# Value products one slot later and directly behind the scores, in the attention of layer 2

## The diff under test

TensorE takes the value products of a unit four slots after its scores instead of three. They stand directly behind the scores that open the slot, ahead of the v product and the first turn; before, they stood between the first turn and the qk product. The fold, ScalarE's copy of the outputs and its copy of the finished sum come one slot later. No instruction is added or removed.

```diff
@@ tensor(self, pe, on)
             if (n := self.due(slot, 0)) is not None:
                 self.tensor_score(pe, on, n, 0)
                 self.tensor_score(pe, on, n, 1)
+            if (n := self.due(slot, 4)) is not None:
+                self.tensor_times_v(pe, on, n)
             self.tensor_shared(pe, on, slot, ("v",))
             if (n := self.due(slot, 2)) is not None:
                 self.tensor_turn(pe, on, n, 0)
-            if (n := self.due(slot, 3)) is not None:
-                self.tensor_times_v(pe, on, n)
             self.tensor_shared(pe, on, slot, ("qk",))
             if (n := self.due(slot, 2)) is not None:
                 self.tensor_turn(pe, on, n, 1)
-            if (n := self.pair_end(slot, 4)) is not None:
+            if (n := self.pair_end(slot, 5)) is not None:
                 self.tensor_fold(pe, on, n)
             self.tensor_experts(pe, on, slot)
@@ scalar(self, a, on)
-            if (n := self.pair_end(slot, 3)) is not None:
+            if (n := self.pair_end(slot, 4)) is not None:
                 self.scalar_outputs(a, on, n)
-            if (n := self.pair_end(slot, 4)) is not None and n % L2_PAIRS == L2_PAIRS - 1:
+            if (n := self.pair_end(slot, 5)) is not None and n % L2_PAIRS == L2_PAIRS - 1:
                 self.scalar_mixed(a, on, n // L2_PAIRS)
```

## What the kernel has to compute

```python
q = (z @ wq @ fcq_w + fcq_b).reshape(b, n, 16, 64)
k = (z @ wk @ fck_w + fck_b).reshape(b, n, 16, 64)
v = (z @ wv @ fcv_w + fcv_b).reshape(b, n, 16, 64)
scores = jnp.einsum('bihd,bjhd->bhij', q, k) / scale
attn = jax.nn.softmax(scores, axis=-1)
out = jnp.einsum('bhij,bjhd->bihd', attn, v)
return out.reshape(b, n, 1024) @ fco_w + fco_b
```

## Where the time went without the edit

| what | us |
|---|---|
| device time of the profiled execution | 2894.1 |
| its span in the trace | 2892.3 |
| TensorE (PE) busy with matmuls in the span | 2604.8 |
| VectorE (DVE) busy | 1941.5 |
| ScalarE (ACT) busy | 1318.8 |
| first and last exponential of layer 2 (L2045) | 1328.3 and 2086.3 |
| one ScalarE copy of turned scores (L2089) | 0.60 |
| one ScalarE copy of a bank of outputs (L2110) | 0.59 |
| start of a second turn, and of the product after it | 1704.59 and 1705.02 |
| granted clock from 1400 to 2100 us, share of full speed | 1.00 |

### One profiled run, no edit

The page is one execution under the profiler, slowest core; times in us unless marked ns, Lnnn a source line. Parts: engine busy times, 40 slices in busy tenths (PEclk is TensorE's granted clock), DMA queues, the critical chain, the costliest instruction groups (busy, mean ns, idle before and its releaser), DMA issues.

```text
span 2892.3 us, 40595 instructions
## 1 busy us (share of the span) xinstructions
PE 2604.8 (90%) x14410; PEld 1696.7 (59%) x14410; DVE 1941.5 (67%) x3806; ACT 1318.8 (46%) x3421; POOL 1243.0 (43%) x1116
## 2 busy tenths in 40 slices
PE   6796799999999999979999999999987988888988
PEld 3474355555555555545556666665546877776766
DVE  5999477786877777646787777776655273656633
ACT  4564424434334344244556666664442233455433
POOL 2661367777777677734653333320001340333331
PEclk8898899999999999979999999999987786899888
DMA  4462200000000000019222222221003221212113
GB/s 166 159 219 72 98 1 1 1 1 1 1 1 1 1 1 1 1 65 227 58 63 66 67 64 70 63 68 30 1 33 98 71 73 29 60 40 59 32 48 96
DMA packets 172520, 159.38 MB, mean 55 GB/s; under 512 B 98736, under 2 KB 149296, under 8 KB 171504
## 3 DMA queue, kind: packets, MB, share of 16 engines
q1 hardware_dynamic: 149536, 90.75, 11.3%
q0 software_dynamic: 22784, 66.05, 7.4%
HBM read 126.99 MB, written 59.51 MB: 64 GB/s over the span
## 4 chain that ended last, share of the span: by engine, by line
PE 44%; DVE 6%; ACT 3%; issue 1%; SPq 0%; DMA 0%; POOL 0%; DVEq 0%; ACTq 0%
PE bank L65 39%; PE bank L2075 4%; DVE work L3311 1%; ACT L3253 1%; ACT weights_odd L2959 0%; DVE work L3093 0%; DVE work L2031 0%; SPq L3102 0%; PE bank L2906 0%; DVE weights_odd L3361 0%; DVE weights_odd L3359 0%; DVE work L3510 0%; DVE weights_even L3311 0%; PE bank L668 0%; DVE work L2008 0%
## 5 line engine op out<-in xcount | busy, mean ns | idle before, releaser
L1514 POOL TENSOR_TENSOR work<-work 128x512 f32<-128x512 f32 x384 | 495.1, 1289 | 300.7 <-DVE work L1506 280.3
L65 PE MATMUL bank<-work 64*128 64x256 f32 (+5 forms) x4384 | 587.2, 351 | 20.1 <-DVE work L3510 7.2
L65 PE MATMUL bank<-weights_odd,normed_channels 128*128 128x512 f32 (+3 forms) x1152 | 516.8, 558 | 53.5 <-DVE work L1506 52.3
L65 PEld LDWEIGHTS bank<-work 64*128 64x128 f32 (+4 forms) x4384 | 412.0, 171 | 218.6 <-issue 140.8
L1506 DVE TENSOR_TENSOR work<-bank,work 128x512 f32<-128x512 f32 x360 | 244.4, 685 | 99.6 <-PE bank L65 95.7
L2045 ACT ACTIVATE work<-bank,work 128x256 f32<-128x256 f32 x512 | 235.9, 473 | 141.6 <-DVE work L2031 141.6
L65 PEld LDWEIGHTS bank<-weights_odd,normed_channels 128*128 128x128 f32 x1152 | 185.7, 197 | 182.4 <-DVE work L1506 94.6
L2031 DVE TENSOR_REDUCE work<-bank 128x2 f32<-128x512 f32 x256 | 164.7, 685 | 141.5 <-PE bank L65 141.3
L1581 ACT ACTIVATE work<-bank,work 128x256 f32<-128x256 f32 x256 | 119.0, 470 | 287.9 <-DVE work L1568 287.6
L595 POOL DMA_INDIRECT weights_even<-in_L_Wx,expert_slots x112 | 115.3, 1030 | 313.6 <-PE bank L668 259.2
L65 PE MATMUL bank<-work,weights_odd 128*128 128x512 f32 (+3 forms) x520 | 207.2, 514 | 34.7 <-ACT work L3275 9.0
(11 more groups left out here) (343 smaller groups left out, 4575.5 us busy)
## 6 DMA issues: line engine op xcount, KB each, us to landing
filter_matrices<-in_L_filters SPq DMA_DIRECT2D x24, 512.0 KB, 8.0
work<-filter_matrices SPq DMA_DIRECT2D x16, 768.0 KB, 4.2
weights_even<-noted_rows SPq DMA_DIRECT2D x56, 132.0 KB, 2.7
noted_rows<-in_empty SPq DMA_DIRECT2D x11, 660.0 KB, 10.6
noted_rows_in<-in_empty SPq DMA_DIRECT2D x8, 660.0 KB, 10.2
weights_odd<-noted_rows_in SPq DMA_DIRECT2D x40, 132.0 KB, 2.2
work<-token_rows SPq DMA_DIRECT2D x16, 256.0 KB, 3.3
token_rows_out<-in_zeros SPq DMA_DIRECT2D x6, 640.0 KB, 20.1
```

Of the source, the lines that this page charges most:

```text
L65: return pe.matmul(out, lhsT, rhs, start=first, stop=last, skip_group_check=True)
L1514: gp.tensor_tensor(self.sum_of(p), self.sum_of(p), self.product_of(p), ALU.add).then_inc(s["l1_add"], 1)
```

## Expected

TensorE was taken to set the pace in layer 2's attention slots. From 2893 us, minus 19 for adjacency, plus 27 for the v and qk bank, plus 7 for outputs, gave about 2908 us, range 2885 to 2924.

## Timing with the edit

Change in run time: +1.1%.

The kernel with the change took 2923.17 us (median of 6 runs, 2919.19 to 2928.83), against 2891.75 us (6 runs, 2889.51 to 2893.39) before. The ratio is 1.011, with a 95% interval of 1.0097 to 1.0123. It became 31.4 us slower (the medians). The profiled execution has a span of 2918.2 us, against 2892.3 us.

What follows compares the result with a forecast made beforehand.

Steps and rivals of the forecast that it cites:

- What bounds the stretch: Attention slots of layer 2: TensorE sets the pace, VectorE waits for it in 72 slots, nothing shown holding TensorE back.
- the wait for the shared bank: 60 slots with a v product: qk waits for VectorE to empty the bank, 0.45 us each, 27 us in all.
- the saving from adjacency: Scores and value products side by side drop one change of product shape: 0.15 us in 128 slots, 19 us saved.
- a wait that the prediction had named and put at nearly nothing: Second turn waits for VectorE's copy of the first; qk's 0.97 us was to hide nearly all of it.
- the bank of outputs: Value products meet ScalarE's copy of the outputs: 0.25 us in some 28 pairs without expert work, 7 us added.

## Looking back

### Why the prediction was right in its direction and too small

**What bounds the stretch.** The prediction said that TensorE paces the attention of layer 2 and is held by next to nothing there. That held: before, the chain of waits between 1700 and 1760 us is TensorE alone.

**The main cause: the wait for the shared bank.** The v and the qk product of a slot are written to one bank. With the value products moved out from between them, only the first turn (transposes of the probabilities) of 0.5 us stands there, and qk waits until VectorE's addition has read v out of the bank. This wait is the main cause of the 31.4 us: 0.42 us in each of 60 slots, 25 us. The prediction worked this out as a bank free 1.9 us after the v product's start, and a wait of 0.45 us in 60 slots, 27 us. Measured: the addition done after 1.85 us and qk begun after 1.91 us, TensorE's step from first turn to qk 0.95 us where the turn needs some 0.5, and 24.8 us lost in the 60 slots with v. With only the v product put ahead of the value products the kernel took 2905.0 us instead of 2923.2; with the addition on half of its columns, and TensorE's order unchanged, 2906.8 us, as 0.27 us less addition gave TensorE 0.26 us. So 16 to 18 of the 31 us came back by taking this one wait away or shortening it. Neither kernel takes it away without a price: v ahead of the value products costs 0.08 us more itself and uncovers a wait of 0.08 us for the second turn, and the halved addition still takes 0.42 us. A kernel with v and qk in banks of their own, which would take away the wait alone, was not run. The Trainium skill, in "PSUM — Partial Sum Buffer", section "Summary: rules for kernel authors", advises a different bank for a product while another is being read, with the guard by bank. The trace agrees as far as it goes: with one bank for both, qk stood behind the reader of v 60 times.

**The step that failed: the saving from adjacency.** The prediction gave 0.15 us a slot, 19 us in 128, to scores and value products side by side, because one change of product shape would drop out. Its own rows had 0.10 us for that at most (a turn of 0.53 us between the two kinds, 0.43 us elsewhere), so the term was an estimate above its evidence. It measured zero: a slot without v took 4.08 us up to the end of its second turn against 4.07, and of the loss in the 72 slots with expert work 15.0 us are in the 36 with v and 0.4 us in the 36 others. Scores still hold TensorE for 1.07 us with the value products behind them, exactly as with a turn behind them. The first turn did get 0.09 us cheaper. But the second turn then waited for VectorE's copy of the first and came 0.10 us later, a wait that the prediction had named and put at nearly nothing. The Trainium skill, "TensorEngine Tiling (Array Packing)", section "Key Properties", says that changing the tiling mode drains TensorE. The trace doesn't contradict it, and no run here measures such a drain by itself: scores use 64 rows by 128 columns and the value products 128 rows by 64, as the profile's weight loads of 64*128 and 128*64 show, so side by side there is still a change between them.

**The last term: the bank of outputs.** The prediction had 7 us, 0.25 us in each of some 28 pairs without expert work. The size came near by luck, and the place was wrong. Those waits are few (weight loads waited 4.9 us in 11 times for the copy of the outputs, up to 2120 us), and the slots that have neither v nor expert work lost 1.5 us in all. The price is at the end of the layer, 8.4 us, which the prediction had no term for: there two more waits of 1.2 us came in, and TensorE ran part of it at the lower clock. From the first row maximum of the last unit to the last residual it took 14.9 us before, 17.0 us with the same position and the old lag, and 20.7 to 23.3 us in four kernels with a lag of four. So most of it belongs to the lag. The clock has a part in it: the four took 20.7 us at a granted clock of 0.92 in this stretch, 21.9 us at 0.84, and 23.1 and 23.3 us at 0.78, while the other two had 1.00. Drawn on to 1.00 these give some 19.3 us, so by this estimate about 4 of the 8.4 us are waits and 4 are the lower clock.

**The sum.** 27 us for the bank was right, against 25 measured; 7 us for outputs stood by luck near the 8.4 us of the end; the 19 us of saving weren't there. Without them the sum would have been 2927 us, and 2923.2 us were measured, though the 4 us between them hide that layer 2 lost 35 us in the profiled execution and layer 3 gave 7 back. The forecast of 2908 us, 15 us slower, had the right sign and half the size; the measured median lies within 1 us of the upper edge of its range of 2885 to 2924 us.

**What stays open.** Layer 3 took 793.2 us before and 786.0 us after in the profiled executions, with the same program, and 786 to 789 us in the four other altered kernels. In its last 190 us the granted clock was 0.88 before and 0.94 after. Only one execution of before was profiled, so whether an altered layer 2 brings this about isn't known. Without these 7 us the loss would be the 35 us of layer 2. What made the clock fall at the end of layer 2 isn't shown either.

### What to carry to other kernels

Before moving work out from between two products that share a bank, count what is left there: product, latency, the reader's duration and the hand-back. What the moved work did there was to cover that time, though it had nothing to do with the bank. An extra slot of lag isn't free either: it puts off the end, where nothing covers the waits, and it may move a reader of a ring's buffer into the slot in which the buffer is filled again. A saving taken from differences between two distances in a trace should be believed only when the new neighbour's distance has been seen.

### What the runs showed of the hardware

- What follows the scores makes no difference to them: 1.07 us up to a turn, a v product or value products. The value products hold TensorE 1.01 to 1.02 us, whether a turn or a product of 512 columns follows. Turns and v products do depend on their neighbours: a turn takes 0.59 us between scores and value products, 0.53 us between v and value products, 0.50 us between value products and qk, and 0.43 to 0.46 us between two products of full shape, and v takes 1.05 us ahead of value products, 0.96 to 0.97 us ahead of a turn.
- A wait that ends just before it is needed still cost some 0.08 us: VectorE's copy was done 0.89 us after qk's start (1709.49 against 1708.60), but the weight load of the second turn began 0.12 us later instead of ahead, under qk, and the turn came 1.04 us after qk instead of 0.96 to 0.97.
- TensorE's clock fell at the end of the layer: TensorE had waited 0.88, 0.87 and 1.18 us before three products within 7 us, and between 2113 and 2127 us its products took up to twice as long. The kernel before had waits of 0.45 to 1.75 us at the same work and kept 1.00. The fold took 1.92 us there, and 1.02 us at full clock.
